# Output projection first in a slot, compact masks on VectorE, and a rearranged hand-over to the experts in a Mamba-2 and mixture-of-experts block

### What does this kernel compute?

```python
# x: (4, 512, 256); per sequence: norm, state-space layer, residual, norm, experts, residual
h = layernorm(x) * (1 + ca) + sa
gate, h_BC, dt = split(h @ W_in.T)                  # 4096, 4096 + 2 * 128, 64
hidden, Bm, Cm = split(silu(conv4(h_BC)))           # causal, four taps
Gm = einsum('bclhn,bcshn->bclsh', Cc, Bc)           # chunks of 32 tokens
M = Gm * L_tri                                      # per head and chunk, 32 x 32
y = einsum('bclsh,bcshp->bclhp', M, hidden * dt) + (state term of the chunk) + D * hidden
yf = y * silu(gate)
x = x + ga * ((norm_w * yf * rsqrt(mean(yf * yf) + 1e-5)) @ W_out.T)
h = layernorm(x) * (1 + cb) + sb
probs = softmax(h @ gate_w.T)                       # 64 experts, the best 6 of each token
x = x + gb * (sum over the 6 of share * expert(h) + shared_down(silu(g) * u))
```

### What does the change do?

The diff below is cut to its core; the other edits of it shift steps beside the slots by one or two places, and set a wait for what moved. The mask becomes a product of 128x256 elements on VectorE (`mc`), and four copies on ScalarE put its four bands of 32 partitions on the diagonal blocks of `m`, which GpSimd zeroes once. TensorE does the output projection ahead of the `ssm` product, and VectorE makes `y` of a pair at the start of the next slot. ScalarE splits the next input weights ahead of the squares, and GpSimd makes their low part ahead of its sum. The filling moves from behind the gap into the slots and covers every row of each expert's region (64 regions of 512 rows for each sequence, against 65 blocks of 128 rows in all before). Eight of the shared expert's 12 units now come behind the gap, with the counts and owners of the tiles between them, and the expert weights are asked for ahead of the rows.

```diff
-REGION = TOKENS + P
+REGION = TOKENS
-GAP = 29
-SHARED_AT = (5, 7, 10, 13, 17, 20, 23, 24, 25, 26, 27, 28)
+GAP = 27
+INNER_AT, DOWN_AT = {5: (0,), 8: (1,), 11: (2,), 16: (3,)}, {11: (0,), 16: (1, 2)}
+SPREAD_UNITS = 4
 # SP
+            def empty_rows(b, e):
+                at_ = e * REGION + b * SEQ
+                sp.dma_start(grouped_rows[at_:at_ + SEQ, :].rearrange("(n p) r -> p n r", p=P),
+                             zeros_out[:, None, :].broadcast_to([P, SEQ // P, ROW])).then_inc(S["xs_zero"], 16)
...
                     load_out(b, j, j % 2)
+                    for e in range(j * EXPERTS // PAIRS, (j + 1) * EXPERTS // PAIRS):
+                        empty_rows(b, e)
...
-            sp.wait_ge(S["fill_rows"], 1)
-            for e in range(0, EXPERTS // 2, 4):
-                for row in four(fill_row, e, SPARE - P):
-                    sp.dma_start(grouped_rows[bass.ds(row, P), :], zeros_out[:, :]).then_inc(S["xs_zero"], 16)
             sp.wait_ge(S["owners"], 2)
-            sp.wait_ge(S["xs_zero"], 16 * (EXPERTS + 1))
+            owners = four(owner_no, 0, EXPERTS - 1)
+            for i in range(DEEP):
+                load_weights(i, owners[i])
+            sp.wait_ge(S["xs_zero"], 16 * (BATCH * EXPERTS + 1))
 # PE, slot
-                if do_mid:
-                    pe.wait_ge(S["m_done"], g)
-                    (the ssm product)
                 if do_out:
                     (the output projection)
+                if do_mid:
+                    pe.wait_ge(S["m_done"], CPT * g)
+                    (the ssm product)
 # PE, behind the gap
+            for u in range(SPREAD_UNITS, UNITS):
+                inner_shared(u)
+                down_shared(u - 1)
+                (at units 4, 5 and 6: the products for counts, offsets and owners)
...
             pe.wait_ge(S["owners"], 2)
+            fill(24)
             pe.wait_ge(x_in[0], 16)
-            fill(24)
 # ACT, slot
+                if take_out:
+                    act.wait_ge(S["mc_done"], g)
+                    act.wait_ge(S["ssm"], START["ssm"] + g - 1)
+                    for c in range(CPT):
+                        r = slice(c * CHUNK, (c + 1) * CHUNK)
+                        f(m[r, :, :, r].rearrange("p t h l -> p (t h) l"), mc[r, :, :, :].rearrange("p t h l -> p (t h) l"),
+                          ACT.Identity).then_inc(S["m_done"], 1)
+                if next_in:
+                    take_in(b, j + 1, 1 - par)
                 if finish:
                     f(ysq[:, :], y[:, par, :], ACT.Square).then_inc(S["y_sq"], 1)
-                if next_in:
-                    take_in(b, j + 1, 1 - par)
 # ACT, behind the gap
-            act.wait_ge(S["fill_rows"], 1)
-            for e in range(EXPERTS // 2, EXPERTS, 4):
-                for row in (rows e to e + 3 of fill_row):
-                    act.dma_start(grouped_rows[bass.ds(row, P), :], zeros_out[:, :]).then_inc(S["xs_zero"], 16)
 # DVE, slot
+                if finish:
+                    (yt and y of pair j - 2, which stood at the end of the slot before)
                 if do_mid:
-                    v.tensor_tensor(m[:, :, :, :].rearrange("p t h (r l) -> p (t h) r l", l=CHUNK),
-                                    e[:, :, None, :].broadcast_to([P, TILES * 2, CPT, CHUNK]),
-                                    gmask[:, :, :, :].rearrange("p t h (r l) -> p (t h) r l", l=CHUNK), ALU.mult)\
-                        .then_inc(S["m_done"], 1)
+                    dve.wait_ge(S["m_done"], CPT * (g - 1))
+                    v.tensor_tensor(mc[:, :, :, :], el[:, j - 1, :, :, :],
+                                    gsame[:, :, None, :].broadcast_to([P, TILES, 2, CHUNK]), ALU.mult).then_inc(S["mc_done"], 1)
 # POOL
+                if next_in:
+                    take_in(b, j + 1, 1 - par)
                 if finish:
                     (the sum of squares)
-                if next_in:
-                    take_in(b, j + 1, 1 - par)
...
+                pool.wait_ge(S["xs_zero"], 16 * ((c + 1) * EXPERTS + 1))
                 (send)
```

More of the change, by code:

```diff
@@ L51 @@
 TINY = -1.0
-TAIL = {"std": 0, "inv": 1, "mm": 2, "scale": 2, "add": 4}
-NORM = {"mean": 0, "centre": 0, "square": 2, "variance": 3, "eps": 3, "std": 4, "rstd": 5, "spread": 6, "xhat": 6, "h": 7,
-        "low": 8}
+TAIL = {"std": 0, "inv": 1, "mm": 2, "scale": 3, "add": 4}
+NORM = {"mean": 0, "centre": 1, "square": 2, "variance": 3, "eps": 4, "std": 4, "rstd": 5, "spread": 6, "xhat": 7, "h": 8,
+        "low": 9}
 ROUTE = {"logits": 16, "lsub": 17, "exp": 18, "prob": 19, "top": 20, "taken": 21, "rank": 22, "key": 23, "rows": 24,
          "turn": (21, 24), "copy": (22, 25), "send": 25}
-DTBC = {"dt": 0, "z": 0, "zabs": 1, "exp": 2, "ln": 3, "plus": 4, "turn": 5, "at": 5, "at_hi": 6, "at_lo": 7,
-        "bc": (8, 13), "tap0": (9, 13), "taps": (10, 14), "silu": 17}
+DTBC = {"dt": 0, "z": 1, "zabs": 1, "exp": 2, "ln": 2, "plus": 3, "turn": 4, "at": 5, "at_hi": 6, "at_lo": 7,
+        "bc": (8, 13), "tap0": (9, 14), "taps": (10, 15), "silu": 18}
 NORM_OF_NEXT = 9
-NORM_AT, DTBC_AT, DTBC_AT_FIRST = 6, 4, 10
+NORM_AT, DTBC_AT, DTBC_AT_FIRST = 5, 3, 11
 SENDS = 3
@@ L231, in program @@
             bcf = sb("bcf", [P, 2, SEQ], on=part)
-            gmask = sb("gmask", [P, TILES, 2, P], on=part)
+            gsame = sb("gsame", [P, TILES, CHUNK], on=part)
+            mc = sb("mc", [P, TILES, 2, CHUNK], on=part)
             ebuf = sb("e", [P, RING, SEQ], on=part)
@@ L410, in _ @@
                 load_rows(i, early[i])
-            owners = four(owner_no, 0, EXPERTS - 1)
-            for i in range(DEEP):
-                load_weights(i, owners[i])
             for n in range(DEEP, ETILES, 4):
@@ L607, in slot @@
                     i.then_inc(S["gate"], 1)
-                if do_mid:
-                    pe.wait_ge(S["xt_done"], START["xt_done"] + g)
-                    pe.wait_ge(S["m_done"], g)
-                    pe.wait_ge(S["y_skip"], START["y_skip"] + g - 1)
-                    for t in range(TILES):
-                        for hd in range(2):
-                            head = slice(hd * HEAD_DIM, (hd + 1) * HEAD_DIM)
-                            i = mm(p_y[head, t * P:(t + 1) * P], xt[:, t, head], m[:, t, hd, :], start=True, stop=True)
-                    i.then_inc(S["ssm"], 1)
                 if do_out:
@@ L624, in slot @@
                     i.then_inc(S["out_mm"], 1)
+                if do_mid:
+                    pe.wait_ge(S["xt_done"], START["xt_done"] + g)
+                    pe.wait_ge(S["m_done"], CPT * g)
+                    pe.wait_ge(S["y_skip"], START["y_skip"] + g - 1)
+                    for t in range(TILES):
+                        for hd in range(2):
+                            head = slice(hd * HEAD_DIM, (hd + 1) * HEAD_DIM)
+                            i = mm(p_y[head, t * P:(t + 1) * P], xt[:, t, head], m[:, t, hd, :], start=True, stop=True)
+                    i.then_inc(S["ssm"], 1)
             pe.wait_ge(S["first_in"], 32)
@@ L682, in _ @@
                 beside(b, 1)
-                pe.wait_ge(S["g_done"], 2 * (b + 1))
+                pe.wait_ge(S["g_done"], CPT * (b + 1))
                 for j in range(2, PAIRS):
@@ L730, in _ @@
                 beside(BATCH, j)
-                if j in SHARED_AT:
-                    u = SHARED_AT.index(j)
+                for u in INNER_AT.get(j, ()):
                     if u == 0:
@@ L735, in _ @@
                     inner_shared(u)
-                    if u:
-                        down_shared(u - 1)
-            down_shared(UNITS - 1)
[L740 to L749, removed]
+                for u in DOWN_AT.get(j, ()):
+                    down_shared(u)
+            for u in range(SPREAD_UNITS, UNITS):
+                inner_shared(u)
+                down_shared(u - 1)
+                if u == SPREAD_UNITS:
+                    pe.wait_ge(S["rank_read"], 2 * BATCH)
+                    mm(p_count[0:EXPERTS, :], base[:, :], ident[:, 0:8], start=True, stop=True).then_inc(S["count_mm"], 1)
+                if u == SPREAD_UNITS + 1:
+                    pe.wait_ge(S["tiles_done"], 1)
+                    mm(p_offset[0:EXPERTS, :], upto_e[0:EXPERTS, :], tiles_row[0:EXPERTS, 0:8],
+                       start=True, stop=True).then_inc(S["offset_mm"], 1)
+                if u == SPREAD_UNITS + 2:
+                    pe.wait_ge(S["passed"], 3)
+                    pe.wait_ge(S["h_copied"], GTILES)
+                    mm(p_owner[:, 0:ETILES], ones[0:EXPERTS, :], passed[0:EXPERTS, :], start=True, stop=True)
+                    mm(p_owner[:, ETILES:2 * ETILES], ones[0:EXPERTS, :], row_of[0:EXPERTS, :], start=True, stop=True)\
+                        .then_inc(S["owner_mm"], 1)
+            down_shared(UNITS - 1)
             def turn(i):
@@ L979, in _ @@
             f(before_r[:, :], before, ACT.Identity).then_inc(S["setup_hi"], 1)
+            act.wait_ge(S["zero_set"], 3)
             for b in range(BATCH):
@@ L1008, in _, with shared_silu @@
```

(102 more changed lines are left out.)

37 lines of the change are left out of this document (5 added, 32 removed).

### Where does the old version spend its time?

One profiled execution on the slowest core, in us unless ns is written; L12 is line 12 of the kernel. 1 busy time (PEld: TensorE's weight loads), 2 busy tenths in 40 slices (PEclk: granted clock), 3 DMA queues, 4 the chain that ended last, 5 costly groups with the idle time before them and its releaser, 6 DMA issues.

```text
span 1597.0 us, 29497 instructions
## 1 busy us (share of the span) xinstructions
PE 1455.7 (91%) x9760; PEld 1132.0 (71%) x9760; DVE 1273.0 (80%) x2139; ACT 970.9 (61%) x1732; POOL 659.4 (41%) x554
## 2 busy tenths in 40 slices
PE   6799999799999889999889999868379999999979
PEld 5666666666766666676576776557269999998979
DVE  2788889698899788989779889833458998898954
ACT  3766666667565566656465656433158888888830
POOL 0134334243337433436714445811425555445530
PEclk9899999999999899999989999988789999999989
DMA  5211213121213321122512112200879899998858
GB/s 189 78 58 58 60 60 112 64 67 53 60 61 121 135 60 51 60 60 86 177 52 60 60 60 73 94 28 17 263 224 306 292 298 304 296 303 285 255 193 269
DMA packets 113734, 215.74 MB, mean 135 GB/s; under 512 B 17689, under 2 KB 65447, under 8 KB 112560
## 3 DMA queue, kind: packets, MB, share of 16 engines
q1 hardware_dynamic: 95536, 167.41, 33.5%
q0 software_dynamic: 13440, 42.19, 7.2%
q10 hardware_dynamic: 4608, 4.26, 0.9%
HBM read 177.65 MB, written 44.50 MB: 139 GB/s over the span
## 4 chain that ended last, share of the span: by engine, by line
PE 62%; DVE 19%; issue 6%; ACT 6%; DMA 3%; ACTq 2%; SPq 2%; POOL 0%; DVEq 0%; POOLq 0%
PE bank L622 12%; PE bank L445 11%; PE bank L447 10%; PE bank L446 10%; PE bank L616 6%; DVE e L1136 4%; DVE m L1168 3%; PE bank L811 3%; PE bank L786 2%; PE bank L599 2%; DVE ew_lo L1069 2%; ACT e L874 2%; DVE xt L1174 2%; DVE yt L1186 2%; DVE e L1191 1%
## 5 line engine op out<-in xcount | busy, mean ns | idle before, releaser
L1513 POOL TENSOR_TENSOR ssq<-ssq,ysq 128x512 f32<-128x512 f32 x128 | 165.9, 1296 | 419.5 <-ACT ysq L945 419.0
L1136 DVE SCALAR_TENSOR_TENSOR e<-bank,scal,e 128x511 f32<-128x511 f32 (+2 forms) x384 | 286.4, 746 | 29.2 <-ACT e L940 20.2
L1595 POOL DMA_INDIRECT outputs<-hsw,x_rows x160 | 185.1, 1157 | 214.5 <-DVE hsw L1459 195.5
L445 PE MATMUL bank<-h_hi,wi_hi 128*128 128x512 f32 x512 | 246.5, 481 | 19.9 <-issue 13.8
L622 PE MATMUL bank<-e,wn 128*128 128x512 f32 x512 | 257.5, 627 | 0.0
L940 ACT ACTIVATE e<-bank,scal 128x512 f32<-128x512 f32 x128 | 99.5, 778 | 186.3 <-PE bank L447 186.2
L1500 POOL TENSOR_TENSOR wi_lo<-wi,wi_hi 128x512 fp32r<-128x512 f32 x128 | 165.0, 1289 | 107.8 <-ACT wi_hi L822 107.8
L447 PE MATMUL bank<-h_hi,wi_lo 128*128 128x512 f32 x512 | 205.5, 401 | 0.0
L446 PE MATMUL bank<-h_lo,wi_hi 128*128 128x512 f32 x512 | 205.3, 401 | 0.0
L1069 DVE TENSOR_TENSOR ew_lo<-ew,ew_hi 128x864 fp32r<-128x864 f32 x160 | 168.6, 1054 | 42.7 <-ACT ew_hi L822 38.5
L822 ACT ACTIVATE ew_hi<-ew 128x864 fp32r<-128x864 f32 x160 | 146.0, 913 | 53.8 <-DMA ew<-expert_w 53.5
(11 more groups left out here) (233 smaller groups left out, 3440.7 us busy)
## 6 DMA issues: line engine op xcount, KB each, us to landing
ew<-expert_w SPq DMA_DIRECT2D x160, 432.0 KB
wi<-in_w SPq DMA_DIRECT2D x128, 256.0 KB, 2.7
x_rows<-grouped SPq DMA_DIRECT2D x160, 130.0 KB, 3.2
wo<-out_w SPq DMA_DIRECT2D x128, 128.0 KB, 2.4
got<-outputs SPq DMA_DIRECT2D x16, 768.0 KB, 4.3
seg_wb<-seg_const POOLq DMA_DIRECT2D x4, 2048.0 KB, 8.3
seg_wa<-seg_const POOLq DMA_DIRECT2D x4, 2048.0 KB, 8.4
grouped<-zeros_out SPq DMA_DIRECT2D x33, 130.0 KB, 3.3
```

The costliest lines, as they stand in the source:

```text
L445: mm(out, w_hi, x_hi, start=first, stop=False)
L1136: v.scalar_tensor_tensor(dst[:, d:], src[:, 0:SEQ - d], taps(TAPS - 1 - d), dst[:, d:], ALU.mult, ALU.add).then_inc(S[done], 1)
L1513: g_.tensor_tensor(ssq[:, :], ssq[:, :], ysq[:, :], ALU.add).then_inc(S["ssq_done"], 1)
L1595: g_.indirect_dma_start(outputs, bass.IndirectOffsetOnAxis(x_rows[:, i % XD, EMB:EMB + 1].bitcast(U32), 0), y_rows[:, i % YD, :], None, bo ...
```

### How fast was the old version?

| what | us |
|---|---|
| median of three runs | 1597.38 |
| the profiled execution's own time | 1598.83 |
| its span in the trace | 1597.0 |
| PE busy | 1455.7 (91%) |
| DVE busy | 1273.0 (80%) |
| ACT busy | 970.9 (61%) |
| POOL busy | 659.4 (41%) |
| 345 to 560 us: PE busy in 215 us, most slots of the second sequence | 204.7 |
| 1120 to 1150 us: PE busy in 30 us, granted clock 0.77 | 13.4 |
| 1150 to 1180 us: PE busy in 30 us, granted clock 0.67 | 12.1 |
| start of the last sequence's first send; end of its 24th | 1111.6; 1143.3 |
| 128 mask products of VectorE in all | 157.1 |

### What was predicted before the run?

TensorE was taken to bound plain slots, beside a loop of nearly equal length. From 1597: +3 slots, -28 hand-over, +3 fills, -3 smaller masks gave 1572 us, between 1550 and 1606.

### Faster or slower?

New time over old: 1.0048, so close to no change.

The changed kernel took 1609.97 us, the median of 34 runs; the kernel before, in as many runs beside it, took 1599.79 us. The ratio is 1.0048, with a 95% interval of 1.0033 to 1.0064: slower by about half a per cent. Two of the changed kernel's runs, 1618.6 and 1619.4 us, count as slow, and the ratio leaves them out. Single runs of the changed kernel spread from 1594 to 1619 us, those of the kernel before from 1593 to 1608.

What follows compares the result with a forecast made beforehand.

Steps and rivals of the forecast that it cites:

- The slots: All slots together: about +3 us, lost copies and table loads against fewer waits for VectorE.
- The hand-over: From the slots' end to the expert rows: without fills at the end, the last of 24 sends bounds it; about 28 us less.
- the warming products: 24 TensorE products ahead of the expert rows, ending at 1174 before; forecast to end near 1146.
- the loop from one projection to the next: Plain slot, hidden projection to the next: 6.3 to 6.9 us against 6.17, low end taken because activations overlap by 0.1.
- the four copies: ScalarE's mask copies of 256 elements ahead of wi_hi, charged at 0.33 to 0.49 us each.
- GpSimd's sends and passes: Three sends and two element-wise passes fill slots of 6.78 us too, so taking VectorE's load away gives little there.
- The fills: 136 MB moved inside the slots, where transfers are busy about a fifth of the time; 3 us of added waiting.
- smaller masks at the start of each sequence: Smaller masks, made once a sequence, save 3 us in all.
- The strongest way to the other side: Copies cost 0.49 us each, a 6.9 us loop sets nearly all slots, outweighing the hand-over: 1629 us; chance of slower 0.13.

### Why was the prediction wrong?

The forecast was 1572 us, 25 below the 1597 that it started from; the measured time was 1610, slower than the kernel before by 10. **The main cause is a ring through three engines that the compact mask closed.** The copies wait for VectorE's mask, ScalarE splits the next input weights only behind them, and GpSimd's low part, which opens the next slot, waits for that. The slots ended 41.7 us later, which used up a hand-over that was 44.9 us shorter. With the full mask put back and all else as changed, the slots ended 38.9 us sooner and the kernel took 1575.6 us.

**The hand-over, forecast at 28 us less.** With the fills gone from its end, the sending of the last tokens and the shared units were to bound it. The mechanism held and the size was too small: from the end of the slots to the first transposed expert rows it was 134.6 us and is 89.7. The last send ends 72.3 us behind the end of the slots; it was 104.1 before, and the forecast had about 89. The forecast stopped at the warming products, though. Behind them VectorE had 9.5 us of routing shares that had been hidden by the fills, and the first tiles ran at 1.2 GHz for about 27 us: 12.4 us given back. The net, 32.5 us less, is near the forecast by luck, as the two errors nearly cancel.

**The slots, forecast at +3 us; they took +41.7.** This is the step that failed. The prediction added up the loop from one projection to the next (up to the first tap 2.00, the tap 0.78, four copies, the split 0.62, the low part 1.27, and 0.3 more), took its low end, and was right about the sum of it in plain slots, 6.15 us against 6.17, though not about its terms: the four copies took 1.7 us and not 1.3, and the first tap and the next projection came sooner. But the sum took it for granted that the mask is there when the first tap is done: ScalarE's wait for VectorE stood at nothing in it. In slots in which VectorE has other work the mask isn't there yet; ScalarE waited 51.6 us for it in all. I had written that GpSimd's sends and passes fill the 6.78 us of a send slot (one in which tokens go out and VectorE makes routing shares) anyway, and asked only what a lighter VectorE gives, not what waits for it now. A send slot takes 7.8 us, with ScalarE idle for the mask 1.51 us of it. With the mask made first on VectorE and the copies still ahead of the split, that wait was down to 3.1 us, the send slots took 6.7 to 7.2 us and the slots ended 28.9 us sooner, at 1577.0 us in all. With the split ahead of the copies instead they ended 22.9 us sooner, at 1591.5 us. Either cut opens the ring. The send slots are the plainest case and not the whole: they hold 13.1 of the 41.7 us.

**The lengths within the ring were read from rows of another order.** The two routing products of a send slot took 0.41 and 0.43 us beside GpSimd's sends. The change moved them beside GpSimd's element-wise passes, where they take 1.31 and 1.24 us on average. With GpSimd's sum replaced by a fill that reads nothing, the second went back to 0.43 us, and the slots ended 31.0 us sooner; the fill is also 0.8 us shorter than the sum, so not all of that need be the product's. The Trainium skill has this in "SBUF — State Buffer", section "Who interferes with whom": a VectorE instruction with both inputs in SBUF contends with a GpSimd instruction that reads SBUF, and not with one that only writes. The runs agree on both halves: one and the same product took 1.31 us beside the reading sum and 0.41 us beside the fill.

**The fills, charged at 3 us.** They cost the slots nothing. The old slots with all fills inside them ended at 1036.8 us, 1039.2 before, and the input weights land in 2.7 us with them and without. Charging nothing would have been right. The 3 us in all that smaller masks at the start of each sequence were to save do not show either: the first two slots of a sequence took 0.9 to 1.4 us longer than before.

**The strongest way to the other side** was named as copies of 0.49 us in every slot, 1629 us. The direction was right, the mechanism only half: a copy takes 412 ns, plain slots stay at 6.15 us, and the loss sits in the slots where VectorE is late and where ScalarE has more to do. The chances were 0.13 for slower and 0.04 for the same, which is what half a per cent is by a bar of 2%; both were too low for a change that puts an engine with waits of its own ahead of the step that opens every slot.

What is left, some 15 us between the slots with the mask first on VectorE (1052.0) and the old ones (1036.8), is 13.4 us in slots that send nothing, 1.5 us at the ends of the sequences and 0.3 in the send slots. The second slot of every sequence takes 6.3 to 6.5 us against 5.3 to 5.5, and one slot of the first sequence 10.2 against 7.7. In that one three table loads of 1.28 us each stand ahead of the first tap, two in the old slots: the change also moved steps beside the slots by one or two places. That is read from the traces; no run put these steps back alone.

### What carries over to other kernels?

When work moves to another engine, look at what stands behind it in that engine's queue: a step that waits lends its wait to all that follows, here to the one step that opens the next slot. Put what opens the next round ahead of what waits for a third engine, or make the awaited operand first. And when an order changes, the durations of the rows before are safe only for work that keeps its neighbours; where two engines share a read path, a product of 0.42 us can become one of 1.3.

### What did the runs show of the hardware?

- An activation over 32 partitions and 256 elements took 412 ns, one over 128 partitions and 256 elements 400 to 417 ns, and 494 to 497 ns with a scale read from memory. Cutting partitions by four gave nothing; four such copies took 1.72 us.
- VectorE's 128x256 product with both inputs in SBUF took 0.41 to 0.43 us alone, beside GpSimd's sends or beside its fill, and in the changed kernel 1.3 to 1.4 us beside a reading pass of GpSimd (1.27 us long). The three taps, one input of which is in PSUM, took 746 ns each on average in both kernels, in the kernel before with GpSimd's sum beside them.
- In the changed kernel TensorE, after a wait of 2.2 us, fell to 1.2 GHz and stayed there for about 27 us while fully busy; with the split ahead of the copies, and with the mask first on VectorE, it was back at 2.4 GHz within about 4 us after a wait of 5.0 us. A gap's length alone doesn't tell what follows. In all four traces with such a stretch the clock had fallen once already and come back some 7 us before it; in the two with the 5.0 us wait it had been at 2.4 GHz for 48 us. The first eight expert tiles cost 18 us at the one clock and 29 at the other, 11 us apart in runs of one and the same shape of work; how much of the changed kernel's spread of 25 us comes from it wasn't measured.
